# A fused ViT layer with routed experts: order of the weight pieces, two-part routing of the last image, and another PSUM bank for the places

**Profiler page.** One profiled execution on the slowest core, in us unless ns is written; L12 is line 12 of the kernel. 1 busy time (PEld: TensorE's weight loads), 2 busy tenths in 40 slices (PEclk: granted clock), 3 DMA queues, 4 the chain that ended last, 5 costly groups with the idle time before them and its releaser, 6 DMA issues.

```text
span 1849.7 us, 29190 instructions
## 1 busy us (share of the span) xinstructions
PE 1630.2 (88%) x10992; PEld 1116.3 (60%) x10992; DVE 1165.1 (63%) x1977; ACT 940.0 (51%) x1565; POOL 369.2 (20%) x296
## 2 busy tenths in 40 slices
PE   7796999999999999999999999998867343999998
PEld 6463556456646655665566466644433232999998
DVE  2377687767777776768687777767656512444443
ACT  0465565756575666557565756565555121222222
POOL 0202001210210021001202100210003323455553
PEclk9898999999999999999999999999987765999999
DMA  4313325241604351352426043512443253566663
GB/s 164 86 52 69 64 79 131 47 109 52 160 2 117 81 122 31 104 123 64 95 66 142 19 109 79 133 24 69 106 91 56 71 111 104 176 201 203 205 200 136
DMA packets 131378, 187.45 MB, mean 101 GB/s; under 512 B 22222, under 2 KB 96476, under 8 KB 131116
## 3 DMA queue, kind: packets, MB, share of 16 engines
q1 hardware_dynamic: 112828, 120.48, 27.5%
q0 software_dynamic: 17984, 63.81, 10.7%
q10 hardware_dynamic: 432, 1.31, 0.2%
HBM read 84.44 MB, written 51.68 MB: 74 GB/s over the span
## 4 chain that ended last, share of the span: by engine, by line
PE 69%; DVE 12%; issue 8%; ACT 4%; DMA 3%; SPq 2%; POOL 1%; POOLq 0%; ACTq 0%; DVEq 0%
PE ps L561 12%; PE ps L803 11%; PE ps L575 11%; PE ps L528 8%; DVE nmax L1219 6%; PE ps L791 3%; PE ps L612 3%; PE ps L633 3%; PE ps L549 3%; ACT pr L930 3%; PE ps L635 3%; PE ps L634 3%; PE ps L588 3%; PE ps L595 1%; PE ps L502 1%
## 5 line engine op out<-in xcount | busy, mean ns | idle before, releaser
L1219 DVE TENSOR_REDUCE nmax<-ps 128x1 f32<-128x1024 f32 x512 | 622.8, 1219 | 231.9 <-PE ps L561 226.7
L930 ACT ACTIVATE pr<-ps,nmax 128x1024 f32<-128x1024 f32 x512 | 570.0, 1113 | 304.9 <-DVE nmax L1219 291.1
L561 PE MATMUL ps<-st 96*128 96x512 f32 x1024 | 404.0, 479 | 76.8 <-ACT pr L930 67.7
L561 PEld LDWEIGHTS ps<-st 96*128 96x128 f32 x1024 | 171.0, 194 | 275.8 <-ACT pr L930 137.5
L575 PE MATMUL ps<-pr,vs 128*32 128x256 f32 x4096 | 279.4, 394 | 18.4 <-DVE vs L1031 16.0
L803 PE MATMUL ps<-wd,hg 128*128 x1704 | 222.7, 287 | 0.0
L803 PEld LDWEIGHTS ps<-wd,hg 128*128 128x128 f32 x1704 | 210.0, 192 | 0.0
L575 PEld LDWEIGHTS ps<-pr,vs 128*32 128x32 f32 x4096 | 110.9, 111 | 163.7 <-issue 80.9
L962 ACT ACTIVATE hg<-ps 128x512 fp32r<-128x512 f32 x142 | 77.3, 595 | 226.7 <-PE ps L791 226.7
L528 PE MATMUL ps<-wp,xt 128*128 128x256 f32 x672 | 172.8, 379 | 0.0
L891 ACT ACTIVATE ht<-ps,bf 128x512 f32<-128x512 f32 x128 | 87.9, 688 | 125.3 <-PE ps L635 125.3
(11 more groups left out here) (131 smaller groups left out, 1836.2 us busy)
## 6 DMA issues: line engine op xcount, KB each, us to landing
st<-qk SPq DMA_DIRECT2D x192, 256.0 KB, 5.1
xt<-x_in SPq DMA_DIRECT2D x58, 384.0 KB, 3.1
token_rows<-staged_b SPq DMA_DIRECT2D x64, 256.0 KB, 4.8
token_rows<-staged_a SPq DMA_DIRECT2D x64, 256.0 KB, 4.8
token_rows<-hres POOLq DMA_DIRECT2D x8, 1024.0 KB, 5.3
wd<-w_down SPq DMA_DIRECT2D x64, 128.0 KB, 4.4
pr<-x_in SPq DMA_DIRECT2D x6, 384.0 KB, 9.7
rows<-token_rows,slot_from POOLq DMA_INDIRECT x71, 4.7
```

The source lines that it names most:

```text
L561: last = mm(ps[:, 2 * (k % SR) + j, :], stq[:, hh, i * P:(i + 1) * P], stk[:, hh, j * 512:(j + 1) * 512], start=True, stop=True)
L930: actv(pr[:, k % PR, :], ps[:, 2 * (k % SR):2 * (k % SR) + 2, :].rearrange("p a n -> p (a n)"), ACT.Exp, bias=nmax[:, k % 16:k % 16 + 1], ...
L1219: V.reduce_max(nmax[:, k % 16:k % 16 + 1], ps[:, 2 * (k % SR):2 * (k % SR) + 2, :].rearrange("p a n -> p (a n)"), AX_X, negate=True).then_ ...
```

**Starting point.**

| what | value |
|---|---|
| time, median of 3 runs | 1850.87 us |
| profiled execution, its own time | 1851.56 us |
| span of the profiled execution | 1849.7 us |
| TensorE busy | 1630.2 us (88%) |
| VectorE busy | 1165.1 us (63%) |
| ScalarE busy | 940.0 us (51%) |
| GpSimd busy | 369.2 us (20%) |
| mean granted TensorE clock | 0.950 of full speed |

**Task.**

```python
h = embed(x) + pos                                  # [8, 1024, 256]
h = h + attn(layernorm(h))                          # attn adds its own input and a gated output
xf = layernorm(h).reshape(-1, 256)
H = gelu(xf @ W1 + b1)                              # hidden 1024, exact GELU
probs = softmax(H @ Wg + bg)                        # 8 experts
assign = argmax(probs)
out = sum over e of where(assign == e, probs[e] * (H @ Wd[e] + bd[e]), 0)
return h + out
```

**Modification.**

- SyncE: the probabilities of the seventh image are stored after loads 0 to 3 instead of ahead of all of them; loads 8 to 13 are issued ahead of every store of the last image's hidden rows. The expert biases go to their place through DRAM, in two DMAs instead of sixteen.
- ScalarE: pieces 4 to 9 are made before the last router part, piece 10 ahead of its first GELU, and 11 to 15 after the GELUs 2, 4, 6, 8 and 10 (of 0 to 15). The high part of the biases is made at step 58 of the last image.
- GpSimd: pieces 0 and 1 are split before the seventh image's places are written; 2 to 6 before `root_3` of the last image; the rest after it.
- The last image is routed as two halves of 4 tiles. The first half's steps run on VectorE between the turns of the second half's hidden blocks, with its own one-hot tensor and its own prefix sum on TensorE, and GpSimd writes its places after the last split.
- For the other images the prefix sum goes to spare bank 1 instead of 0, one step later (48 instead of 47), and the second instead of the first projection of the next image's queries and keys waits until it has been read.

```diff
     table = nc.dram_tensor("slot_table", (SLOTS - ALL_TILES + EXPERTS * ALL_TILES, P), F32).ap()
+    bd_rows = nc.dram_tensor("bd_rows", (2, EXPERTS, D), F32).ap()
     table_flat = table.rearrange("s (p o) -> (s p) o", o=1)
...
         oh = tensor(ctx, "oh", [P, GUARD + TILES + 1, EXPERTS])
+        oh_half = tensor(ctx, "oh_half", [P, 2, GUARD + TILES // 2 + 1, EXPERTS])
         run = tensor(ctx, "run", [P, 3, GUARD + TILES + 1, EXPERTS])
...
         TURN_AT = {G_STEPS + 7 + j: j for j in range(8)}
-        PREFIX_AT = G_STEPS + 15
+        PREFIX_AT = G_STEPS + 16
         DOWN_AT = {G_STEPS + 12 + 4 * m: m for m in range(4)}
+        HALF_PREFIX = 5
+        HALF_AT = {0: (0, 1), 1: (2, 3), 2: (4, 5), 3: (6,), 6: (10, 11), 7: (12, 13)}
         QK0_AT = {G_STEPS + 17 + 3 * j + c: (j, c) for j in range(4) for c in range(2)}
...
                         store_hidden(b - 1, u)
-                    store_prob(b - 1)
+                    if after:
+                        store_prob(b - 1)
 
...
             sp.wait_ge(S["g_mm"], 4 * IMAGES)
-            for m in range(8):
+            for m in range(4):
                 load_down(m)
-            load_down(8)
-            load_down(9)
+            store_prob(IMAGES - 2)
+            for m in range(4, 8):
+                load_down(m)
+            sp.wait_ge(S["bd_low"], 1)
+            sp.dma_start(bd_rows.rearrange("a e d -> e a d"), bd_parts.bitcast(F32)).then_inc(S["bd_out"], 16)
+            for m in range(8, 14):
+                load_down(m)
             store_hidden(IMAGES - 1, 0)
-            load_down(10)
-            load_down(11)
-            store_hidden(IMAGES - 1, 1)
-            load_down(12)
-            load_down(13)
-            store_hidden(IMAGES - 1, 2)
             load_down(14)
             load_down(15)
-            store_hidden(IMAGES - 1, 3)
+            for u in range(1, 4):
+                store_hidden(IMAGES - 1, u)
             store_prob(IMAGES - 1)
-
-            sp.wait_ge(S["bd_low"], 1)
             sp.wait_ge(S["bd_zero"], 1)
-            for part in range(2):
-                for e in range(EXPERTS):
-                    sp.dma_start(bd[part:part + 1, e, :].bitcast(F32), bd_parts[e:e + 1, part, :].bitcast(F32)
-                                 ).then_inc(S["bd_in"], 16)
+            sp.wait_ge(S["bd_out"], 16)
+            sp.dma_start(bd[0:2].bitcast(F32), bd_rows).then_inc(S["bd_in"], 16)
             for i in range(2):
...
 
-            def place(b):
+            def place(b, unit, tiles):
                 wait(pool, "table_in", 16)
-                wait(pool, "addr_ready", b + 1)
-                for t in range(TILES):
+                wait(pool, "addr_ready", unit + 1)
+                for t in tiles:
                     nc.gpsimd.indirect_dma_start(
...
                     front(b + 1, 1 - par)
+                if not after:
+                    split_down(0)
+                    split_down(1)
                 if before:
-                    place(b - 1)
+                    place(b - 1, b - 1, range(TILES))
 
             over_images(pool, image)
-            for m in range(4):
+            wait(pool, "bd_high", 1)
+            nc.gpsimd.tensor_tensor(bd_parts[:, 1], bd_raw, bd_parts[:, 0].bitcast(F32), ALU.subtract
+                                    ).then_inc(S["bd_low"], 1)
+            for m in range(2, 7):
                 split_down(m)
...
 
-            pool.wait_ge(S["bd_high"], 1)
-            nc.gpsimd.tensor_tensor(bd_parts[:, 1], bd_raw, bd_parts[:, 0].bitcast(F32), ALU.subtract
-                                    ).then_inc(S["bd_low"], 1)
-            for m in range(4, WD_PIECES):
+            for m in range(7, WD_PIECES):
                 split_down(m)
+            place(IMAGES - 1, IMAGES - 1, range(TILES // 2))
             pool.wait_ge(S["ff_mm"], 16 * IMAGES)
             nc.gpsimd.memset(bd[:].bitcast(F32), 0.0).then_inc(S["bd_zero"], 1)
-            place(IMAGES - 1)
+            place(IMAGES - 1, IMAGES, range(TILES // 2, TILES))
             pool.wait_ge(S["row_ready"], 1)
...
                     hidden(b, 1, k, 1 if k == 1 else k)
-
-            def prefix(r):
-                wait(pe, "r_oh", r + 1)
-                mm(spare(0)[:, 0:(TILES + 1) * EXPERTS], up[:], oh[:, GUARD:].rearrange("p t e -> p (t e)"),
+                    if b == IMAGES - 1 and k == HALF_PREFIX:
+                        prefix(b, ps[:, 0, :])
+
+            def prefix(unit, o):
+
+                wait(pe, "r_oh", unit + 1)
+                hot, sums = (oh, run[:, 2]) if unit < IMAGES - 1 else (oh_half[:, unit % 2], run[:, 1])
+                count = (TILES if unit < IMAGES - 1 else TILES // 2) + 1
+                mm(o[:, 0:count * EXPERTS], up[:], hot[:, GUARD:GUARD + count].rearrange("p t e -> p (t e)"),
                    start=True, stop=False)
-                mm(spare(0)[:, 0:(TILES + 1) * EXPERTS], ones[:].bitcast(F32),
-                   run[:, 2, GUARD:].rearrange("p t e -> p (t e)"), start=False, stop=True).then_inc(S["r_mm"], 1)
+                mm(o[:, 0:count * EXPERTS], ones[:].bitcast(F32),
+                   sums[:, GUARD:GUARD + count].rearrange("p t e -> p (t e)"), start=False, stop=True).then_inc(S["r_mm"], 1)
 
...
                         if after:
-                            wait(pe, "tr_read", b * 8 + 15)
+                            wait(pe, "tr_read", b * 8 + 16)
                         else:
-                            wait(pe, "g_tanh", b * 4 + 3)
-                        prefix(b - 1)
+                            wait(pe, "g_tanh", b * 4 + 4)
+                        prefix(b - 1, spare(1))
                     if after and k in QK0_AT:
...
                             wait(pe, "tr_read", b * 8 + 16)
+                        if j == 1 and c == 0:
                             wait(pe, "r_read", b)
...
 
-            wait(pe, "lg_done", 2 * IMAGES)
-            prefix(IMAGES - 1)
+            prefix(IMAGES, ps[:, 1, :])
 
...
             pe.wait_ge(S["slots_in"], 1)
-            pe.wait_ge(S["bd_in"], 16 * 2 * EXPERTS)
+            pe.wait_ge(S["bd_in"], 16)
 
...
                     actv(nt_high[:, j % 2, (j // 2) * HALF:(j // 2 + 1) * HALF], ps[:, j, :], ACT.Identity).then_inc(S["xt_high"], 1)
+                if b == IMAGES - 1:
+                    high_down(10)
                 for hf in range(2):
...
                         high_down(DOWN_AT[k])
+                    if not after and k == max(DOWN_AT) + 2:
+                        wait(act, "bd_raw_in", 16)
+                        actv(bd_parts[:, 0], bd_raw, ACT.Identity).then_inc(S["bd_high"], 1)
                     if k in GATE_AT and GATE_AT[k][1] == 1:
...
             over_images(act, image)
-            act.wait_ge(S["bd_raw_in"], 16)
-            actv(bd_parts[:, 0], bd_raw, ACT.Identity).then_inc(S["bd_high"], 1)
-            for m in range(4, 9):
+            for m in range(4, 10):
                 high_down(m)
             router(IMAGES - 1)
-            exponentials(IMAGES - 1)
+            exponentials(IMAGES)
 
...
 
-            wide = [P, TILES, EXPERTS]
-            hot = oh[:, GUARD:GUARD + TILES, :]
-
-            def route(r, i):
-
+            def route(unit, i):
+
+                whole = unit < IMAGES - 1
+                count = TILES if whole else TILES // 2
+                tiles = slice(0, TILES) if whole else slice(count * (unit - IMAGES + 1), count * (unit - IMAGES + 2))
+                wide = [P, count, EXPERTS]
+                hot_all = oh if whole else oh_half[:, unit % 2]
+                hot = hot_all[:, GUARD:GUARD + count, :]
+                places = spare(1) if whole else ps[:, unit - IMAGES + 1, :]
                 if i == 0:
-                    wait(dve, "lg_done", 2 * r + 2)
-                    link(V.reduce_max(red[:, 0, :], rl[:], AX_X))
+                    wait(dve, "lg_done", 2 * unit + 2 if whole else unit + IMAGES)
+                    link(V.reduce_max(red[:, 0, tiles], rl[:, tiles], AX_X))
                 elif i == 1:
...
                     first, second = ((1, 2), (0, 2), (0, 4))[i - 5]
-                    src = oh if i == 5 else run[:, i - 6]
-                    ins = V.tensor_tensor(run[:, i - 5, GUARD:, :], src[:, GUARD - first:GUARD + TILES + 1 - first, :],
-                                          src[:, GUARD - second:GUARD + TILES + 1 - second, :], ALU.add)
-                    if i == 7:
+                    src = hot_all if i == 5 else run[:, i - 6]
+                    ins = V.tensor_tensor(run[:, i - 5, GUARD:GUARD + count + 1, :], src[:, GUARD - first:GUARD + count + 1 - first, :],
+                                          src[:, GUARD - second:GUARD + count + 1 - second, :], ALU.add)
+                    if i == (7 if whole else 6):
                         ins.then_inc(S["r_oh"], 1)
...
                 elif i == 10:
-                    wait(dve, "r_mm", r + 1)
-                    wait(dve, "chain", links[0])
```

(77 more changed lines are left out.)

**After the run.** Change in run time: -3.4%.

The changed kernel takes 1787.16 us (median of 4 runs, 1784.99 to 1790.5) against 1849.51 us before (median of 4, one run more than above): 0.9662 of the time, interval 0.964 to 0.9685, 62 us less. The profiled executions span 1849.7 us before and 1788.7 us after. The prediction was 1800 us with a range from 1787 to 1814, so the time lies at the range's lower edge. The direction was right and the gain was taken too small: its sum came to 50.5 us, where the medians differ by 62.4 us and the two traces by 61.0 us.

The account below looks back on a forecast made before the run. Bound by attention steps until the last image; where the change acts, TensorE waits for others. 9.4 + 32.4 + 4.6 - 3 + 5.1 + 2 = 50.5 us, so about 1800 us from 1850.9, range 1787 to 1814.

Parts of the forecast that it names:

- 32.4 us of waiting: Three ScalarE waits for weight pieces among the last image's GELUs: of 34.4 us, 32.4 us were to go.
- 2 us of waiting would stay: Among the GELUs: 2 us of the 34.4 us stay, as only loads 14 and 15 stand behind one store.
- the 9.4 us of that wait: ScalarE's first weight wait, at attention step 44 of the last image: all 9.4 us were to go.
- charged 3 us for splits moved to the attention steps: Splits moved to the attention steps and the projection can hold VectorE: 3 us charged against the gain.
- perhaps 2 us: The other bank for the places was to save perhaps 2 us over seven images.
- The normalisation's term: Last normalisation, held beside GpSimd's splits: three pieces there instead of five, 6.9 us instead of 11.5, 4.6 us less.
- The 5.1 us for four places issued earlier: Slot table waits for eight places issued 1.28 us apart; with four issued earlier, 5.1 us go.
- The strongest way to end slower: Splits stall VectorE at many attention steps, seven images each wait 4 us for the prefix sum, GELUs still wait: 1860 us.

**Why the prediction named the right waits and priced them too low.**

The main cause of the measured gain: weight loads stood in SyncE's queue behind stores that waited for GELUs, and ScalarE waited for the weights between the GELUs. SyncE's timeline of the kernel before shows the first such pair: four stores of hidden rows, and behind them the eight DMAs of the two pieces whose arrival ends the first wait.

```profile
1472.43 3.41 SPq L296 DMA_DIRECT2D token_rows<-staged_b  x4
1475.89 5.67 SPq L319 DMA_DIRECT2D wd<-w_down  x8
```

Before, the three waits there were 11.0 to 12.3 us long, and 62.0 us passed from the first to the last GELU; with loads 8 to 13 ahead of the stores it was 27.0 us. With the old order of loads and pieces put back in the changed kernel, the waits returned at 11.0, 10.8 and 10.7 us, the stretch took 60.2 us, and the time rose from 1787.2 to 1816.5 us. The prediction took 32.4 us of waiting away here, and the stretch is 35.0 us shorter between the two traces; that 2 us of waiting would stay was right (1.55 us). The waits account for 32.9 us of the 35.0. For the rest the rows suggest TensorE's clock behind the waits, though no run shows it alone. In the kernel before, the matmuls of the hidden layer after a wait (TensorE's timeline) took 0.63 us and came back to their 0.40 us only after 3 to 5 us. Here they are behind the first wait:

```profile
1484.39 0.80 PE L633 MATMUL ps<-nt_high,wf 128*128 128x512 f32 x1 [10.64 <-ACT ht L891]
...
1485.83 0.63 PE L633 MATMUL ps<-nt_high,wf 128*128 128x512 f32 x1
...
1487.11 0.51 PE L633 MATMUL ps<-nt_high,wf 128*128 128x512 f32 x1
...
1487.93 0.40 PE L633 MATMUL ps<-nt_high,wf 128*128 128x512 f32 x1
```

The step that failed is the one from a wait to its price, most of all at attention step 44 of the last image, where ScalarE waited for the first weight piece. The prediction took the 9.4 us of that wait and then charged 3 us for splits moved to the attention steps, together 6.4 us. Between the traces the stretch from step 44 to the final projection lost 12.3 us. With only the first four loads moved ahead of the store of the probabilities, the kernel before fell from 1852.7 to 1839.1 us and this stretch from 56.7 to 42.7 us: 9.35 us of wait and 4.6 us more. Of these, 3.7 us lie where the kernel before had a granted clock of 0.50 (1.2 GHz) for the 12 us after the wait and this one 1.00. The charge of 3 us for the splits was too high: four kernels with the splits moved took 42.4 to 44.4 us for the stretch, against 42.7 us with the splits in their old places, which is 0.3 us less to 1.7 us more. Holding VectorE back in this stretch was no new event. Already in the kernel before one 0.29 us multiplication took 3.9 us beside a run of four splits, and in the changed kernel one took 3.3 us beside a run of two.

That the other PSUM bank for the places' prefix sum would save "perhaps 2 us" was a guess with no row under it. With the bank and its order of waits alone the kernel took 1847.3 us instead of 1852.7, a ratio of 0.9968 (0.995 to 0.9986), and the last image's step 44 was reached 6.5 us sooner; TensorE's idle time ahead of the projections fell by 9.6 us. Between the two main traces only 3.4 us show up at this point: the changed kernel's execution came there 1.4 to 3.5 us later than the four other kernels with the same bank.

The normalisation's term, 4.6 us for three splits beside it instead of five, measured 5.3 us. The 0.7 us over are the length of the small split of the biases, which stood ahead of the five on GpSimd (0.71 us) and has also moved. But 1.3 us were given back at once: the first hidden matmuls of the changed kernel took 0.63 us each where those before took 0.40, and the first GELU came 8.1 us after the normalisation instead of 6.8. The mechanism was right and can be taken further. With the remaining splits held back until the normalisation was done, its eight tiles took 2.9 us instead of 10.3 and the kernel 1782.5 us.

The page "SBUF — State Buffer" of the Trainium skill, section "Who interferes with whom", has this as a lock on a port pair: a `tensor_scalar` on VectorE can be in a mode that needs the pair, and "Whoever issues first gets the shared pair for the whole instruction; the other **fully blocks**". The traces agree that VectorE is blocked and not slowed, and they go further, for one tile stood still for 13.3 us while a single split takes 2.4 us: it was held through the run of five and the split of the biases ahead of them, not for one instruction.

The 5.1 us for four places issued earlier were about right. With the last image routed whole again in the changed kernel, the stretch from last GELU to the reading of the table took 28.1 us instead of 21.3 and the GELUs 1.0 us less, 5.8 us in all; the time was 1792.2 us instead of 1787.2, which scatter alone could also bring. Between the traces the stretch from last GELU to the reading of the table lost 6.3 us, for about 1 us that the first half's routing adds among the GELUs.

The strongest way to end slower, that each of seven images would pay 4 us for the later prefix sum and that the splits would stall VectorE step after step, did not come about: from the first image's final projection to the seventh's the kernels with the later prefix sum took 1020.7 to 1021.5 us instead of 1026.4 and 1026.5 us.

By stages the 61.0 us between the traces are: 3.4 up to step 44, 12.3 from there to the projection, 5.3 in the normalisation, less 1.3 behind it, 35.0 among the GELUs, 6.3 from there to the table, and 0.2 after it (figures rounded).

**What to carry to other kernels.**

A wait that stops TensorE costs its own length and then the stretch in which the matmuls run at 1.2 GHz; where rows of the same kernel show such a stretch behind a wait, price both (9.35 us of wait cost 14.0 us here). In a queue that keeps program order, put loads that are ready to go ahead of stores that wait for compute, as far as buffers allow. Work on GpSimd that is off the path should not lie in one run beside VectorE's elementwise work on SBUF, since the run's whole length is what VectorE may lose.

**What the runs showed of the hardware.**

TensorE's granted clock fell to 0.50 (1.2 GHz) during the wait at step 44 (it was 1.00 up to 1378 us and 0.50 from 1380 us on) and stayed there for the whole 12 us behind it, in which TensorE was busy for 9.9 us. A low stretch also came without any such wait. The changed kernel was at 0.50 from 1387 to 1399 us, behind steps in which TensorE was busy for 8.4 of 12 us, and its time from step 44 to the projection was 1.3 to 2.0 us above that of the three other kernels with the splits moved. Those three also fell to 0.50 near there, between 1382 and 1384 us; the kernel with the old splits and only the four loads moved stayed at 1.00 until 1406 us, and why the clock falls with the moved splits was not tested.

One `tensor_scalar` of 0.4 us on VectorE was held until GpSimd's run of splits ended, 13.3 us beside five, 8.0 us beside three and 5.7 us beside two; the run itself was not slowed (2.3 us for each split beside it, 2.4 us alone). VectorE's reductions out of PSUM ran at their 1.22 us beside a run of four such splits.
